# Two transformer layers on one core: another order of work for the last two token tiles

### What is the reference?

```python
# x, ctx: [8, 128, 128]; 8 heads of 64; float32
def model(x, ctx):
    h = layernorm(x)                              # layer 0: bidirectional cross attention
    o1 = softmax((ctx @ Wq2) @ (h @ Wk1).T * s) @ (h @ Wv1)
    o2 = softmax((h @ Wq1) @ (ctx @ Wk2).T * s) @ (ctx @ Wv2)
    a = sigmoid(alpha)
    x = x + (o1 * a + o2 * (1 - a)) @ Wout + bout                # x1
    h = layernorm(x)                              # one shared expert, top-1 gate, capacity T // 8
    p = softmax(h @ Wg); best = argmax(p)
    kept = (number of earlier tokens with the same choice) < capacity
    x = x + kept * p[best] * (h @ We + be)                       # x2
    h = layernorm(x)                              # layer 1: cross attention
    x = x + softmax((h @ Wq) @ (ctx @ Wk).T * s) @ (ctx @ Wv) @ Wo + bo   # x3
    h = layernorm(x)                              # 8 experts, top-1, capacity 160 by probability rank
    p = softmax(h @ router_w.T); e = argmax(p)
    rank = number of tokens of the same choice with a larger p (ties: the earlier token)
    e = e if rank < 160 else 0
    return x + relu(h @ W1[e] + b1[e]) @ W2[e] + b2[e]
```

### Which lines change?

The last pipeline step and the tail are put in another order on every engine. In the last step both halves of the second attention's probabilities are transposed and weighed ahead of tile 6's router product, and the joined heads (`att_at`) are copied in two halves directly, ahead of tile 6's exponentials. In the tail the halves of tile 6's attention come later, the odd heads of tile 7 are divided, transposed and copied in two parts of two heads each (`divide_part`, banks `t_odd` and `m0`), tile 7's joined heads (`att_bt`) are copied in halves, and its router rows are scaled on ScalarE instead of VectorE. `hidden0`'s units, the rank comparisons, `out0` and the `keep_awake` matmuls move between them. In the diff the runs of unchanged lines are left out.

```diff
         G0 = NT - 2
-        HID0 = ([(c, 0, 4, b) for c, b in enumerate((m1, s_even, s_odd, o_b))]
+        HID0 = ([(c, 0, 4, b) for c, b in enumerate((m1, s_even, m1, s_even))]
      + [(c, 4, NT - 1, b) for c, b in enumerate((m0, s_even, s_odd, m1))]
...
  nc.gpsimd.tensor_tensor(minus_r2[:, :], rstd_2[:, 1:2], minus_one[:, :], ALU.mult).then_inc(b2_rstd, 1)
+ move_vl(NT, True)
  rstd(mv_c, rstd_c, c_mv, c_rstd, NT - 1)
- move_vl(NT, True)
  x2_and_bias(NT, True)
...
- def exp_half(par, low_s, tmm_before, n_before, done, n, by=-1.0):
+ def exp_half(par, low_s, tmm_before, n_before, done, n, by=-1.0, parts=False):
...
                                      bias=low[:, par, c:c + 1], scale=by, accum_out=wsum[:, par, c:c + 1])
+         if parts and c == 1:
+             last.then_inc(done, 1)
      last.then_inc(done, 1)
...
          queries(ql[:, :, :], chunks(m0), ql_mm, ql_sb, nB)
-     if c:
+     if c and nxt:
          out_of_psum(h_ct[:, :], o_b[:, 0:P], ct_mm, ct_sb, nC)
...
      turned(1, d2_tmm, d2_tsb, nA)
-     if c:
+     if not nxt:
+         out_of_psum(h_ct[:, :], o_b[:, 0:P], ct_mm, ct_sb, nC)
+         for cc in range(0, C, 2):
+             act.wait_ge(oa_mm, nA)
+             nc.scalar.copy(att_at[:, cc:cc + 2, :], chunks(o_a)[:, cc:cc + 2, :]).then_inc(oa_sb, 1)
+     if c and nxt:
          out_of_psum(lg_all[:, bass.ds(k - 2, 1), :].rearrange("p a e -> p (a e)"), o_b[:, P:P + E], cl_mm, cl_s, nC)
...
          exp_half(0, dl_low, d2_tmm, nA, dl_exp, nB)
-     out_of_psum(att_at[:, :, :], chunks(o_a), oa_mm, oa_sb, nA)
+     if not nxt:
+         out_of_psum(lg_all[:, NT - 3, :], o_b[:, P:P + E], cl_mm, cl_s, nC)
+     if nxt:
+         out_of_psum(att_at[:, :, :], chunks(o_a), oa_mm, oa_sb, nA)
      if b:
...
+ out_of_psum(h_bt[:, :], t_even[:, 0:P], bt_mm, bt_sb, NT)
  token_exp(1, 0, G0)
+ hidden0(0)
+ gate_exp(NT)
  turned(0, dl_tmm, dl_tsb, NT - 1)
- hidden0(0)
- out_of_psum(h_bt[:, :], t_even[:, 0:P], bt_mm, bt_sb, NT)
- hidden0(1)
- turned(1, dl_tmm, dl_tsb, NT - 1)
- gate_exp(NT)
  out_of_psum(prob_row[:, 0:4 * P], m1[:, :], row_mm, row_sb, 1)
  out_of_psum(prob_row[:, 4 * P:G0 * P], s_odd[:, 0:(G0 - 4) * P], row_mm, row_sb, 2)
- out_of_psum(att_bt[:, :, :], chunks(o_b), ob_mm, ob_sb, NT - 1)
+ hidden0(1)
  out_of_psum(h_2t[:, :], t_even[:, 0:P], b2t_mm, b2t_sb, NT)
- hidden0(2)
  for c in range(0, C, 2):
...
      nc.scalar.activation(ql[:, c:c + 2, :], chunks(m0)[:, c:c + 2, :], ACT.Copy, scale=-SCALE).then_inc(ql_sb, 1)
+ turned(1, dl_tmm, dl_tsb, NT - 1)
  exp_half(0, dl_low, dl_tmm, NT - 1, dl_exp, NT, minus_r2[:, :])
- exp_half(1, dl_low, dl_tmm, NT - 1, dl_exp, NT, minus_r2[:, :])
+ exp_half(1, dl_low, dl_tmm, NT - 1, dl_exp, NT, minus_r2[:, :], parts=True)
+ out_of_psum(att_bt[:, :, :], chunks(o_b), ob_mm, ob_sb, NT - 1)
  turned(0, dl_tmm, dl_tsb, NT)
+ for q, bank in ((0, t_odd), (1, m0)):
+     act.wait_ge(dl_tmm, both(NT) + q)
+     nc.scalar.copy(probs_t[:, 1, 2 * q:2 * q + 2, :], chunks(bank)[:, 0:2, :]).then_inc(dl_tsb[1], 1)
+ for c in range(0, C, 2):
+     act.wait_ge(ob_mm, NT)
+     nc.scalar.copy(att_bt[:, c:c + 2, :], chunks(o_b)[:, c:c + 2, :]).then_inc(ob_sb, 1)
+ hidden0(2)
+ hidden0(3)
  out_of_psum(ht_all[:, (NT - 2) * P:(NT - 1) * P], m1[:, P:2 * P], ct_mm, ct_sb, NT - 1)
- hidden0(3)
- turned(1, dl_tmm, dl_tsb, NT)
  token_exp(2, G0, NT - 1)
+ out_of_psum(h_ct[:, :], t_even[:, 0:P], ct_mm, ct_sb, NT)
+ act.wait_ge(c_rstd, both(NT))
+ act.wait_ge(c_h, NT)
+ nc.scalar.activation(rows_all[:, NT - 1, 0:D], h_c[:, :], ACT.Copy, scale=rstd_c[:, 1:2]).then_inc(h_all_s, 1)
  hidden0(4)
- out_of_psum(att_bt[:, :, :], chunks(o_b), ob_mm, ob_sb, NT)
  out_of_psum(prob_row[:, G0 * P:(NT - 1) * P], m1[:, 0:P], row_mm, row_sb, 3)
  hidden0(5)
+ token_exp(3, NT - 1, NT)
  hidden0(6)
  hidden0(7)
- out_of_psum(h_ct[:, :], t_even[:, 0:P], ct_mm, ct_sb, NT)
- token_exp(3, NT - 1, NT)
  out_of_psum(ht_all[:, (NT - 1) * P:T], t_even[:, 0:P], ct_mm, ct_sb, NT + 1)
...
          V.tensor_scalar(q2[:, :, :], chunks(m0), -SCALE, None, ALU.mult).then_inc(q2_sb, 1)
-     if not nxt:
-         prob_less(0, G0)
-     if b:
+     if b and nxt:
          divide(0, dl_exp, dl_rec, dl_w, nB, 1.0)
...
          centred(h_b[:, :], x1[:, :], mv_b, b_mv, b_h, nA)
-     if b:
+         prob_less(0, G0)
+         divide(0, dl_exp, dl_rec, dl_w, nB, 1.0)
+     if b and nxt:
          divide(1, dl_exp, dl_rec, dl_w, nB, 1.0)
...
  centred(h_2[:, :], x2[:, :], mv_2, b2_mv, b2_h, NT)
+ divide(1, dl_exp, dl_rec, dl_w, NT - 1, 1.0)
  choices(1, 0, G0)
+
+ def divide_part(q):
+     cs = slice(2 * q, 2 * q + 2)
+     dve.wait_ge(dl_exp, both(NT) + q)
+     V.reciprocal(rsum[:, 1, cs], wsum[:, 1, cs]).then_inc(dl_rec, 1)
+     dve.wait_ge(dl_rec, both(NT) + q)
+     V.tensor_tensor(probs[:, 1, cs, :], probs[:, 1, cs, :], rsum[:, 1, cs].unsqueeze(2).broadcast_to([P, 2, P]),
+                     ALU.mult).then_inc(dl_w, 1)
+
  dve.wait_ge(row_sb, 2)
...
  ranks_before(1)
- ranks_before(2)
...
      V.tensor_scalar(low[:, par, :], low_last[:, par, :], rstd_2[:, 1:2], None, ALU.mult).then_inc(dl_low, 1)
+ ranks_before(2)
+ divide(0, dl_exp, dl_rec, dl_w, NT, 1.0)
+ divide_part(0)
+ divide_part(1)
+ ranks_before(3)
  dve.wait_ge(x3_mm, NT - 1)
...
  stats(rows_all[:, NT - 2, D:2 * D], stat_c, mv_c, c_mv, NT - 1)
- before_earlier(3)
- divide(0, dl_exp, dl_rec, dl_w, NT, 1.0)
+ ranks_before(4)
  normed(rows_all[:, NT - 2, 0:D], rows_all[:, NT - 2, D:2 * D], mv_c, rstd_c, c_rstd, c_h, NT - 1)
- before_later(3)
- divide(1, dl_exp, dl_rec, dl_w, NT, 1.0)
- tied(3)
- before_earlier(4)
+ pick_ids(1, 0, G0)
+ dve.wait_ge(x3_mm, NT)
+ dve.wait_ge(xb2_s, NT)
+ V.tensor_tensor(rows_all[:, NT - 1, D:2 * D], t_odd[:, 0:D], xb2[:, :], ALU.add).then_inc(x3_s, 1)
+ dve.wait_ge(x3_s, NT)
+ stats(rows_all[:, NT - 1, D:2 * D], stat_c, mv_c, c_mv, NT)
+ centred(h_c[:, :], rows_all[:, NT - 1, D:2 * D], mv_c, c_mv, c_h, NT)
  dve.wait_ge(cl_mm, NT - 1)
...
  choice_picks(G0, NT - 1)
- before_later(4)
- tied(4)
  ranks_before(5)
- dve.wait_ge(x3_mm, NT)
- dve.wait_ge(xb2_s, NT)
- V.tensor_tensor(rows_all[:, NT - 1, D:2 * D], m0[:, 0:D], xb2[:, :], ALU.add).then_inc(x3_s, 1)
- dve.wait_ge(x3_s, NT)
- stats(rows_all[:, NT - 1, D:2 * D], stat_c, mv_c, c_mv, NT)
- centred(h_c[:, :], rows_all[:, NT - 1, D:2 * D], mv_c, c_mv, c_h, NT)
- dve.wait_ge(row_sb, 3)
- dve.wait_ge(f_prob, 2)
- before_earlier(G0)
- tied(G0)
...
                  ALU.mult).then_inc(f_less, 1)
- normed(rows_all[:, NT - 1, 0:D], rows_all[:, NT - 1, D:2 * D], mv_c, rstd_c, c_rstd, h_all_s, NT)
  prob_sum(3, NT - 1, NT)
+ dve.wait_ge(row_sb, 3)
+ dve.wait_ge(f_prob, 2)
+ before_earlier(G0)
+ tied(G0)
+ later_row(G0)
  choice_marks(3, NT - 1, NT)
  choice_picks(NT - 1, NT)
- later_row(G0)
  dve.wait_ge(f_prob, 3)
...
  later_row(NT - 1)
- pick_ids(1, 0, G0)
- pick_ids(2, G0, NT - 1)
- pick_ids(3, NT - 1, NT)
+ for r, t0, t1 in ((2, G0, NT - 1), (3, NT - 1, NT)):
+     pick_ids(r, t0, t1)
  dve.wait_ge(rank_mm, 1)
...
- def join_heads(bank, att_t, w, done):
+ def join_heads(bank, att_t, w, done, second=None, n=0):
      for c in range(C):
+         if c == 2 and second is not None:
+             pe.wait_ge(second, n)
          last = mm(bank[:, 0:D], att_t[:, c, :], w[:, c, :], start=(c == 0), stop=(c == C - 1))
...
      weigh(o_a, v1, d1_tsb, nA, True, None)
+     if not nxt:
+         turn_half(0, d2_w, d2_tmm, nA)
+         turn_half(1, d2_w, d2_tmm, nA)
      if b:
...
          turn(o_b[:, 0:P], h_c[:, :], ident[:, :]).then_inc(ct_mm, 1)
-     turn_half(0, d2_w, d2_tmm, nA)
      if nxt:
+         turn_half(0, d2_w, d2_tmm, nA)
          pe.wait_ge(n_sb, k + 2)
-     turn_half(1, d2_w, d2_tmm, nA)
-     if c:
+         turn_half(1, d2_w, d2_tmm, nA)
+     else:
+         weigh(o_a, v2, d2_tsb, nA, False, oa_mm)
+     if c and nxt:
          pe.wait_ge(ct_sb, nC)
...
          project(m0, wq2, c_t, q2_mm)
-     weigh(o_a, v2, d2_tsb, nA, False, oa_mm)
-     if nxt:
+         weigh(o_a, v2, d2_tsb, nA, False, oa_mm)
          pe.wait_ge(kl_sb, nA)
          project(m1, wk1, xn_t, k1_mm)
-     if c:
+     if c and nxt:
          pe.wait_ge(cl_s, nC)
...
          pe.wait_ge(q2_sb, k + 2)
-     join_heads(m0, att_at, wout, x1_mm)
+     join_heads(m0, att_at, wout, x1_mm, None if nxt else oa_sb, nA + 1)
+     if not nxt:
+         pe.wait_ge(ct_sb, nC)
+         mm(o_b[:, P:P + E], h_ct[:, :], rw_t[:, :], start=True, stop=True).then_inc(cl_mm, 1)
...
- def hidden0(u):
+ def hidden0(u, half=None):
      c, t0, t1, bank = HID0[u]
...
      at = c * P if bank is m1 and t0 == NT - 1 else 0
+     if half is not None:
+         part = slice(half * 2 * P, half * 2 * P + 2 * P)
+         last = mm(bank[:, part], w1[:, 0, c * P:(c + 1) * P], ht_all[:, part], start=True, stop=True)
+         if half:
+             last.then_inc(hid0_mm, 1)
+         return
      mm(bank[:, at:at + w], w1[:, 0, c * P:(c + 1) * P], ht_all[:, t0 * P:t1 * P],
...
- pe.wait_ge(d2_tsb[0], NT)
```

(92 more changed lines are left out.)

### What did one profiled run look like?

How to read it: one execution, slowest core, us unless ns; L and a number is a source line. 1 busy time by engine, 2 the same in 40 slices (tenths; PEclk the granted TensorE clock), 3 DMA queues, 4 the chain that set the end, 5 groups by cost and what they waited for, 6 DMA issues and landing times.

```text
span 238.9 us, 5997 instructions
## 1 busy us (share of the span) xinstructions
PE 218.2 (91%) x1995; PEld 177.6 (74%) x1995; DVE 173.4 (73%) x533; ACT 144.0 (60%) x577; POOL 77.7 (33%) x173
## 2 busy tenths in 40 slices
PE   7886979999999999999999999999888699999990
PEld 2744856987897798789778878977757368979980
DVE  2358578779878977987897798779768888613340
ACT  2157187667677866768786676867684755015620
POOL 5001043024412422340243235022411434176463
PEclk9999999999999999999999999999999999999997
DMA  4990030012003000200300030000000000153000
GB/s 122 342 300 12 0 113 3 0 31 83 25 1 110 0 22 21 89 3 19 110 0 22 10 99 0 22 4 0 22 3 0 4 23 22 30 154 107 18 32 27
DMA packets 14096, 11.97 MB, mean 50 GB/s; under 512 B 1461, under 2 KB 11496, under 8 KB 14080
## 3 DMA queue, kind: packets, MB, share of 16 engines
q1 hardware_dynamic: 12960, 9.97, 13.6%
q0 software_dynamic: 752, 1.64, 2.5%
q10 hardware_dynamic: 368, 0.16, 0.2%
HBM read 9.73 MB, written 2.15 MB: 50 GB/s over the span
## 4 chain that ended last, share of the span: by engine, by line
PE 62%; DVE 17%; issue 6%; ACT 5%; SPq 5%; DMA 2%; POOL 2%; DVEq 0%; ACTq 0%; POOLq 0%
PE m L1006 16%; PE s_even L1018 7%; PE o_a L1042 6%; PE m L1053 4%; PE t_odd L1024 3%; ACT probs L486 3%; PE m L1010 3%; PE t_even L1420 3%; PE t_even L1024 3%; DVE probs L666 3%; DMA x_in<-in_x_dram 2%; DVE low L654 2%; PE s_even L1241 2%; PE s_odd L1241 2%; PE m L1410 1%
## 5 line engine op out<-in xcount | busy, mean ns | idle before, releaser
L486 ACT ACTIVATE probs<-s_even,low 128x128 f32<-128x128 f32 x92 | 32.8, 377 | 10.0 <-DVE low L654 10.0
L486 ACT ACTIVATE probs<-s_odd,low 128x128 f32<-128x128 f32 x92 | 33.3, 402 | 0.0
L1006 PE MATMUL m<-xc_t,wk 128*128 128x128 f32 x192 | 27.2, 285 | 1.0 <-DVE q L769 0.6
L1006 PEld LDWEIGHTS m<-xc_t,wk 128*128 128x128 f32 x192 | 23.2, 191 | 5.1 <-issue 2.9
L666 DVE SCALAR_TENSOR_TENSOR probs<-probs,alpha,rsum 128x512 f32<-128x512 f32 x32 | 24.3, 761 | 1.1
L1010 PE MATMUL m<-wv,xc_t 128*128 128x512 f32 x48 | 24.6, 594 | 0.0
L486 ACT ACTIVATION_READ_ACCUMULATOR probs<-s_odd,low 128x1 f32 x92 | 22.2, 242 | 0.0
L1018 PE MATMUL s_even<-k,q 64*128 64x128 f32 x128 | 18.4, 284 | 2.1 <-ACT probs L486 1.5
L486 ACT ACTIVATION_READ_ACCUMULATOR probs<-s_even,low 128x1 f32 x92 | 19.8, 215 | 0.0
L1018 PEld LDWEIGHTS s_even<-k,q 64*128 64x128 f32 x128 | 15.4, 187 | 5.2 <-issue 3.4
L1024 PE MATMUL t_odd<-ident,probs 128*128 128x128 f32 x96 | 14.8, 276 | 4.6 <-DVE probs L666 3.9
(11 more groups left out here) (288 smaller groups left out, 560.2 us busy)
## 6 DMA issues: line engine op xcount, KB each, us to landing
w<-in_L_ffn_W_dram SPq DMA_DIRECT2D x16, 256.0 KB, 3.1
rows_dram<-rows_all SPq DMA_DIRECT2D x8, 128.0 KB, 1.7
wq<-in_L_xattn_Wq_dram SPq DMA_DIRECT2D x3, 256.0 KB, 5.6
wk<-in_L_xattn_Wk_dram SPq DMA_DIRECT2D x3, 256.0 KB, 6.1
wv<-in_L_xattn_Wv_dram SPq DMA_DIRECT2D x3, 256.0 KB, 6.5
x_in<-in_x_dram SPq DMA_DIRECT2D x8, 64.0 KB, 1.9
out_dram<-acc SPq DMA_DIRECT2D x2, 256.0 KB, 2.7
ctx_in<-in_ctx_dram SPq DMA_DIRECT2D x7, 64.0 KB, 2.0
```

What stands on the lines that cost most here:

```text
L486: last = nc.scalar.activation(probs[:, par, c, :], chunks(s_bank[par])[:, c, :], ACT.Exp, bias=low[:, par, c:c + 1], scale=by, accum_out=w ...
L1006: last = mm(chunks(bank)[:, c, :], w[:, c * P:(c + 1) * P], src, start=True, stop=True)
```

### What were the times without the change?

| what | value |
|---|---|
| time, median of 3 runs | 241.68 us |
| the profiled execution's own time | 240.78 us |
| span of the profiled execution | 238.9 us |
| mean granted TensorE clock | 0.995 |
| busy share PE / DVE / ACT / POOL | 91% / 73% / 60% / 33% |
| chain that ended last: PE, DVE, issue, ACT | 62%, 17%, 6%, 5% |

### What was predicted before the run?

It took tile 7's dependent chain to the index list as the bound (168 to 206 us), then TensorE. A 0.6 to 1 us lead, against 0.5 us net cost, took at best 0.5 us off 241.68 us: 241.2 us, range 240.2 to 242.1.

### Did it help?

The kernel needs nearly the same time, 0.35% more.

The changed kernel takes 242.60 us (median of 20 executions, 241.62 to 244.25); the kernel before, beside it, 241.61 us (median of 20, 240.80 to 242.68). The ratio is 1.0035, 95% interval 1.0019 to 1.0050: slower by about 0.85 us (0.0035 of 241.6 us). The profiled execution took 242.95 us, with a span of 240.3 us and a mean granted clock of 0.989.

The account below looks back on a forecast made before the run.

Parts of the forecast that it names:

- About 0.6 us to 1 us is left at the index list: At the index list: of tile 7's last join coming about 3 us sooner, about 0.6 us to 1 us would survive.
- GpSimd's rstd of tile 7 holds ScalarE's row scaling and so the exponential: Tail: behind four additions (2.49 us), tile 7's rstd comes only about 2 us sooner; ScalarE's row scaling waits for it.
- The last join about 3 us sooner: Tile 7's second attention: with quartered odd heads and halved copies, its last join, at 195.28 us before, comes about 3 us sooner.
- The extra tile costs 0.94 us, two keep_awake matmuls give 0.43 us back, net 0.5 us: TensorE behind the index list: five tiles of expert 0 instead of four, two keep_awake matmuls fewer; net cost 0.5 us.
- The other side: Stalled ScalarE order uses up the lead; extra tile and late rank count make about 242.3 us; slower by over 0.2%: chance 0.20.

### Why was the prediction wrong?

It forecast 241.2 us (240.2 to 242.1 us), a gain of up to 0.5 us; the kernel took 242.6 us, 1.0035 times the time before. Below, x3 is the residual sum behind a tile's second attention, which VectorE makes; the rank count is TensorE's sum of all comparisons, from which VectorE makes the index list; times from "the common point" are counted from the transposition of tile 6's h_2, which no kernel moves.

- **The main cause.** Tile 7's x3 came 2.02 us sooner, but 2.07 us of VectorE's work was put behind it: VectorE is busy for 31.75 us before and 31.92 us after the change from the common point to the rank count, and 9.25 us of that, not 7.18 us, lie behind x3. What is new there is tile 6's router and the comparisons of tile 5, which both stand ahead of tile 7's router. The lead is used up there. Then TensorE, which had waited 1.04 us for two hidden units that ScalarE takes after tile 7's exponential, brings the rank count 0.45 us after VectorE is ready, so the index list comes 0.53 us later than before (0.08 us by VectorE's end, 0.45 us by its wait); and one more tile of expert 0's output stands behind the list, which makes the rest 0.50 us longer. Together the first expert starts 1.03 us later. With tile 5's comparisons alone moved behind tile 7's router the list came 0.53 us sooner, where the kernel before has it, and the time was 1.0001 times that before (0.9977 to 1.0025).
- **"About 0.6 us to 1 us is left at the index list".** The step that failed. The sum asked what delays tile 7's exponential on GpSimd and ScalarE. It put at nothing the VectorE work that now stands between tile 7's x3 and its router (tile 6's router and tile 5's comparisons, 2.89 us from 195.88 us on), gave the comparisons of tile 6 no price, and did not ask who is last at the rank count. The list came 0.53 us later. Both engines are nearly bound there. With two hidden units of ScalarE put back ahead of the exponential, TensorE's wait fell from 1.04 to 0.26 us, and the list came only 0.14 us sooner, because VectorE then waits 0.53 us for the exponential. With one comparison of VectorE made twice on top of that, the list moved by 0.89 us, the whole length of it.
- **"GpSimd's rstd of tile 7 holds ScalarE's row scaling and so the exponential".** Wrong step. The four additions ahead of it took 1.69 us and not 2.49 us, the rstd was ready at about 196.5 us of the trace (2.5 us sooner than before, from the common point) and the row scaling ran at 196.60 us, while tile 7's maximum was only taken at 198.77 us; ScalarE then sat idle for 0.76 us ahead of the exponential. What held the exponential was VectorE's order: with tile 5's comparisons (nothing else) moved behind tile 7's router, the maximum came 1.08 us sooner. Only then does ScalarE's order count: there the exponential stands right behind a hidden unit, and VectorE waits 0.47 us for it, where it had waited 0.28 us.
- **"The last join about 3 us sooner".** The direction was right, the size was not: the join came 2.4 us sooner (27.1 us behind the common point, 29.5 us before), and x3 2.0 us, since two products of token ids (0.88 us) stand ahead of x3 on VectorE; with these on GpSimd x3 came 0.45 us sooner still. The lead begins small: tile 7's h_b was only 0.8 us sooner, and the weighing on TensorE that tile 7's x1 waits for came 0.56 us sooner (5.70 us behind the common point, 6.26 us before), directly behind tile 6's scores.
- **"The extra tile costs 0.94 us, two keep_awake matmuls give 0.43 us back, net 0.5 us".** Right: from the list to the first expert's hidden layer 5.32 us before, 5.82 us after, and 5.28 us with the tile and the keep_awake matmuls put back. But putting the tile back alone gains nothing: VectorE then waits 1.34 us for the rank count, the first expert starts 0.35 us later than in the changed kernel, and the ratio is 1.0054 (1.0031 to 1.0076). With the hidden units put back too, the first expert starts 0.48 us sooner than in the changed kernel, at a ratio of 1.0025 (1.0002 to 1.0048).
- **The other side.** The sentence on how it could end slower (the stalled ScalarE order uses up the lead, the list comes no earlier, then the extra tile and a late rank count, 242.3 us) has the outcome nearly right: no lead at the list, an extra tile, a late rank count. Its cause is wrong, since VectorE's order and not ScalarE's used up the lead. It had been taken for the less likely case.
- **A theory of the study that fell.** That VectorE's amount of work alone sets the list: with 0.88 us of it moved to GpSimd, ahead of tile 7's x3, the list came only 0.15 us sooner (41.29 us against 41.44 us). The rest made waits, of 0.27 us and 0.30 us among them. What counts is the work behind x3 and its order.
- **What stays open.** No run has tile 5's comparisons moved and the extra tile put back at once, so it isn't shown in one kernel that the 0.53 us at the list and the 0.50 us behind it add up to the whole loss. Tile 5's comparisons also got 0.29 us shorter in their new place, so how much of the 0.53 us is order and how much their shorter time is an estimate only. The halved copies and the other parts of the change ahead of x3 were not tried alone.

### What carries over to other kernels?

When a chain is moved ahead on an engine that is nearly always busy, add up that engine's work behind the chain's last stage, before and after: what was put behind it is the part of the lead that is lost. Then find out who is last at the next meeting point of two engines; a lead on one is worth nothing until the other comes sooner too, and removing one of two waits can just move the wait over. In this kernel, TensorE work moved from ahead of the index list to behind it came straight onto the path to the first expert (0.50 us), since TensorE is busy from the list to there.

### What did the hardware show that was not expected?

The granted clock of TensorE fell from its upper to its lower level (2.4 to 1.2 GHz) at 207.5 us in the trace of the changed kernel with two hidden units of ScalarE put back ahead of tile 7's exponential, for about 3.5 us, and eight matmuls of 128x128 took 2.08 us and not 1.16 us. Its single waits ahead of that were short: 0.26 us, 0.45 us and 0.46 us, in a stretch of small matmuls with TensorE busy 1.51 of 2.00 us (200 to 202) and 0.54 of 1.00 us (204 to 205). With expert 0's tile put back too, TensorE was busy 1.42 of 2.00 us and 1.00 of 1.00 us in the same stretches, and the clock didn't fall. Nor did it in the changed kernel, with 1.24 of 2.00 us and 1.00 of 1.00 us and a wait of 1.04 us. The Trainium skill's page "TensorE: Matmul & The Clock Gate", Part 1, says that the gate sets the clock by how busy TensorE has been of late, half rate or full. The trace agrees on the two levels (0.50 and 1.00), and here it fell though no wait was longer than 0.46 us.

Four of twelve executions of that kernel had a mean clock of 0.978 or 0.979 and took 243.5 to 244.1 us, against a median of 242.0 us of the others. With the comparison made twice on top of that order, where the trace shows the clock fall at the same place, it was four of six. In all other executions with a recorded clock, of the kernel before, the changed one and the other four edits, a mean below 0.98 came in 5 of 120. So such a fall is likelier with this order, but where it lay is known for the two profiled executions alone, and what in the order brings it on isn't shown. A reordering that opens small waits near the rank count can cost more than the waits, and has to be timed in many executions.

A comparison of 128x768 (float32 in, bf16 out) took 0.88 us on VectorE in the changed kernel, where GpSimd's additions ran beside it up to 198.2 us, and 0.60 us with tile 5's comparisons moved to 199.45 us, when GpSimd was idle (0.61 us in the kernel before, with GpSimd idle too). The Trainium skill's page "GPSIMD Engine Reference", section 1, says that GpSimd's way to SBUF is shared with VectorE, for VectorE instructions in a two-port mode or with two inputs in SBUF. The durations fit that, but no row names the mode of an instruction, and no run here was made to test it.
